# Long convolution of a decoder layer: products added in pairs before the fold, the kernel row split before it is expanded, squares moved to ScalarE

### What does this kernel compute?

```python
def _L0_xattn_ref(k, v, q, ssm_kernel, D, head_dim):   # k = v = context, q = x
    B, HD, L = k.shape
    H = HD // head_dim
    fft_size = 2 * L
    ...
    kv = jnp.einsum('bhil,bhjl->bijhl', k_, v_)
    kv_f = jnp.fft.rfft(kv, n=fft_size)
    kernel_f = jnp.fft.rfft(ssm_kernel, n=fft_size)
    y = jnp.fft.irfft(kv_f * kernel_f, n=fft_size)[..., :L]
    out = y + kv * D[None, None, None, :, None]
    out = jnp.einsum('bijhl,bhil->bjhl', out, q_)
    ...
x = _layernorm(x + _L0_xattn_ref(ctx_2048, ctx_2048, x, L0_xattn_ssm_kernel, L0_xattn_D, 8), axis=-1)
```

### Which lines change?

The five products that `terms` writes to `c_za` keep their shapes, but the first four are added in two pairs on VectorE (`halve`, one addition for two chunks), so that a fold transposes six tiles instead of eight; a fold waits for the sum of its two chunks. `c_residual` moves from the end of VectorE's turn to a place between `terms_first` and the first `halve`. The three products with six instructions for `c_zb` become five instructions. The kernel row is split into high and low parts once, on 32 partitions, and both are expanded by DMA into rings of four; the matrix splits of each head on ScalarE and GpSimd go. ScalarE computes the squares of the context that GpSimd computed.

```diff
             def load_context(h, u, r):
                 wait(sp, c_kvd, h - 3)
+                wait(sp, c_sq, h - 3)
                 sp.dma_start(c_kT[:, u % 4].rearrange("p c w -> p (c w)"),
                              ctxT[bass.ds(h, 1)].rearrange("o p w -> (o p) w")).then_inc(ck_in[u % 4], 16)
-                wait(sp, c_gld, h - 3)
-                sp.dma_start(c_g[:, u % 4, :], hankel[bass.ds(h, 1)].rearrange("o m s -> (o m) s")
-                             ).then_inc(cg_in[u % 4], 16)
+                wait(sp, c_y, (h - 3) * 4)
+                for dst, rows in ((c_gh, hankel[0]), (c_gl, hankel[1])):
+                    sp.dma_start(dst[:, u % 4, :].bitcast(F32), rows[bass.ds(h, 1)].rearrange("o m s -> (o m) s")
+                                 ).then_inc(cg_in[u % 4], 16)
...
             def fold(h, u, c):
 
-                pe.wait_ge(c_z, h * 4 + (c + 1))
+                pe.wait_ge(c_s, h * 2 + (c // 2 + 1))
                 if c == 0:
                     wait(pe, c_ad, h - 1)
                 acc = ps[:, 6 + u % 2, c * P:(c + 1) * P]
-                terms = [c_za[:, c, d] for d in range(ND)]
+                terms = [c_za[:, c, d] for d in (0, 1, ND - 1)]
                 terms += [c_zb[:, c, d] for d in range(ND - 2)]
...
-            def g_high(h, u, r):
-                act.wait_ge(cg_in[u % 4], (r * 2 + u // 4 + 1) * 16)
-                wait(act, c_y, (h - 1) * 4)
-                nc.scalar.activation(c_gh[:, u % 2], c_g[:, u % 4], ACT.Copy).then_inc(c_ghd, 1)
...
+            def squares(h, u, r):
+                act.wait_ge(ck_in[u % 4], (r * 2 + u // 4 + 1) * 16)
+                wait(act, c_kvhd, h - 1)
+                wait(act, c_kvld, h - 1)
+                wait(act, c_kvlu, h - 1)
+                nc.scalar.activation(c_kv[:, u % 2, :, 0:W], c_kT[:, u % 4, :, 0:W], ACT.Square).then_inc(c_sq, 1)
...
             pipelined(act, H, CR, [(copy_logits, 7), (but_first(kv_high), 1),
-                                    (but_first(g_high), 1), (copy_x2T, 6), (copy_q, 1), (c_normalise, 5)])
+                                    (copy_x2T, 6), (copy_q, 1), (c_normalise, 5), (but_first(squares), 0)])
...
-                for d in range(1, ND - 1):
-                    for a0, a1 in ((0, DH - d), (DH - d, DH)):
-                        to = (a0 + d) % DH * B
-                        last = nc.vector.tensor_tensor(zb[:, d - 1, to:to + (a1 - a0) * B],
-                                                       y[:, d // 2, d % 2, a0 * B:a1 * B], q[:, a0 * B:a1 * B], ALU.mult)
+                for a0, a1 in ((0, DH - 1), (DH - 1, DH)):
+                    to = (a0 + 1) % DH * B
+                    nc.vector.tensor_tensor(zb[:, 0, to:to + (a1 - a0) * B],
+                                            y[:, 0, 1, a0 * B:a1 * B], q[:, a0 * B:a1 * B], ALU.mult)
+
+                z2, y2 = zb[:, 1], y[:, 1]
+                for a0, n, to, apart in ((0, DH - 3, 2, W + B), (DH - 2, 2, 0, W + B), (DH - 3, 1, DH - 1, B)):
+                    last = nc.vector.tensor_tensor(
+                        bass.AP(z2.tensor, z2.offset + to * B, [list(z2.ap[0]), [apart, 2], [1, n * B]]),
+                        y2[:, :, a0 * B:(a0 + n) * B],
+                        q[:, a0 * B:(a0 + n) * B].unsqueeze(1).to_broadcast([P, 2, n * B]), ALU.mult)
                 last.then_inc(c_z, 1)
...
+            def halve(pair):
+                def run(h, u, r):
+                    dve.wait_ge(c_z, h * 4 + 2 * (pair + 1))
+                    za = c_za[:, 2 * pair:2 * pair + 2]
+                    nc.vector.tensor_tensor(za[:, :, 0:2], za[:, :, 0:2], za[:, :, 2:4], ALU.add).then_inc(c_s, 1)
+                return run
...
-            pipelined(dve, H, CR, [(kv_low, 1), (terms_first, 2), (terms_rest, 2), (c_residual, 3)])
+            pipelined(dve, H, CR, [(kv_low, 1), (terms_first, 2), (c_residual, 3), (halve(0), 2), (terms_rest, 2),
+                                   (halve(1), 2)])
...
-                for d, first, n in ((0, 0, 2), (2, KV_MID, 2)):
+                for d, first, n in ((1, W, 1), (2, KV_MID, 2)):
...
-            def g_low(h, u, r):
-                pool.wait_ge(c_ghd, h + 1)
-                wait(pool, c_y, (h - 1) * 4)
-                nc.gpsimd.tensor_tensor(c_gl[:, u % 2], c_g[:, u % 4], c_gh[:, u % 2].bitcast(F32), ALU.subtract
-                                        ).then_inc(c_gld, 1)
-
-            pipelined(pool, H, CR, [(kv_low_upper, 1), (g_low, 1), (other_products, 0),
+            pipelined(pool, H, CR, [(kv_low_upper, 1), (other_products, 0),
                                     (lambda h, u, r: scales(u, NSEG + h), 4)])
```

More of the change, by code:

```diff
@@ L89, in decoder_layer @@
     x1r = nc.dram_tensor("x1_reversed", (B * N, D), F32).ap()
-    krev = nc.dram_tensor("kernel_reversed", (H, KW), F32)
-    krev_rows = krev.ap()
-    hankel = bass.AP(krev, 0, [[KW, H], [1, P], [1, L]])
+    krev = [nc.dram_tensor(f"kernel_reversed_{part}", (H, KW), F32) for part in ("high", "low")]
+    hankel = [bass.AP(t, 0, [[KW, H], [1, P], [1, L]]) for t in krev]
     x2r = nc.dram_tensor("x2_rows", (NT * P, D), F32).ap()
@@ L124, in decoder_layer @@
         n_nb = keep("n_nb", [P, NV])
-        p_kern = keep("p_kern", [H, L])
         p_d = keep("p_d", [H, 1])
-        p_rev = keep("p_rev", [H, KW])
         r_slot = keep("r_slot", [P, TOPK, NT], U32)
@@ L136, in decoder_layer @@
         o_b = keep("o_b", [P, 8, D])
+        o_rows = o_b[0:H].rearrange("h u d -> h (u d)")
+        p_kern, p_rev = o_rows[:, 0:L], o_rows[:, L:L + KW]
+        p_hi, p_lo = (o_rows[:, at:at + KW].bitcast(F32R) for at in (L + KW, L + 2 * KW))
         r_l, r_q, r_o1, r_o2 = (keep(f"r_v{i}", [P, NT * E]) for i in range(4))
@@ L170, in decoder_layer @@
         c_xr = sbc("c_xr", [P, CR, D])
-        c_gl = sbc("c_gl", [P, 2, L], F32R)
+        c_kvl = sbc("c_kvl", [P, 2, NC, KV], F32R)
         c_qT = sbc("c_qT", [P, 2, NC, EXT * B])
@@ L179, in decoder_layer @@
         c_kvh = sbc("c_kvh", [P, 2, NC, KV], F32R)
-        c_kvl = sbc("c_kvl", [P, 2, NC, KV], F32R)
-        c_g = sbc("c_g", [P, 4, L])
-        c_gh = sbc("c_gh", [P, 2, L], F32R)
+        c_gh = sbc("c_gh", [P, 4, L], F32R)
+        c_gl = sbc("c_gl", [P, 4, L], F32R)
         c_kT = sbc("c_kT", [P, 4, NC, EXT * B])
@@ L251, in decoder_layer @@
         s_revd = sem("kernel_row_with_d")
+        s_khi, s_klo = sem("kernel_row_high"), sem("kernel_row_low")
         s_krev = sem("kernel_reversed_stored")
@@ L278, in decoder_layer @@
         c_qTp, c_qTs = sem("c_qT_in_psum"), sem("c_qT_copied")
-        c_ghd, c_gld = sem("c_g_high_done"), sem("c_g_low_done")
         c_kvd, c_kvhd, c_kvld = sem("c_kv_done"), sem("c_kv_high_done"), sem("c_kv_low_done")
@@ L283, in decoder_layer @@
         c_z = sem("c_terms_ready")
+        c_sq = sem("c_squares_done")
+        c_s = sem("c_terms_halved")
         c_o = sem("c_fold_done")
@@ L377, in load_context @@
                 wait(sp, c_kvd, h - 3)
+                wait(sp, c_sq, h - 3)
                 sp.dma_start(c_kT[:, u % 4].rearrange("p c w -> p (c w)"),
                              ctxT[bass.ds(h, 1)].rearrange("o p w -> (o p) w")).then_inc(ck_in[u % 4], 16)
-                wait(sp, c_gld, h - 3)
-                sp.dma_start(c_g[:, u % 4, :], hankel[bass.ds(h, 1)].rearrange("o m s -> (o m) s")
-                             ).then_inc(cg_in[u % 4], 16)
+                wait(sp, c_y, (h - 3) * 4)
+                for dst, rows in ((c_gh, hankel[0]), (c_gl, hankel[1])):
+                    sp.dma_start(dst[:, u % 4, :].bitcast(F32), rows[bass.ds(h, 1)].rearrange("o m s -> (o m) s")
+                                 ).then_inc(cg_in[u % 4], 16)
             def store_kernel(s, u, r):
                 if isinstance(s, int) and s == 0:
-                    sp.wait_ge(s_rev0, 1)
-                    sp.wait_ge(s_revd, 1)
-                    sp.dma_start(krev_rows, p_rev[:]).then_inc(s_krev, 16)
+                    sp.wait_ge(s_khi, 1)
+                    sp.dma_start(krev[0].ap(), p_hi.bitcast(F32)).then_inc(s_krev, 16)
+                    sp.wait_ge(s_klo, 1)
+                    sp.dma_start(krev[1].ap(), p_lo.bitcast(F32)).then_inc(s_krev, 16)
             def load_ahead(s, u, r):
@@ L394, in load_ahead @@
                     if h == 0:
-                        sp.wait_ge(s_krev, 16)
+                        sp.wait_ge(s_krev, 32)
                     load_context(h, h, 0)
-            pipelined(sp, NSEG, AR, [(load, 0), (load_constants, 5), (store_kernel, 7), (store, 8), (load_ahead, 8)])
+            pipelined(sp, NSEG, AR, [(load, 0), (load_constants, 5), (store, 8), (store_kernel, 7), (load_ahead, 8)])
             for u in range(4):
@@ L557, in conv @@
                         for a, b in ((c_gh, c_kvh), (c_gh, c_kvl), (c_gl, c_kvh)):
-                            last = nc.tensor.matmul(acc, a[:, u % 2, g], b[:, u % 2, m, lo:hi],
+                            last = nc.tensor.matmul(acc, a[:, u % 4, g], b[:, u % 2, m, lo:hi],
```

(25 more changed lines are left out.)

### Where does the old version spend its time?

One profiled execution on the slowest core, in us unless ns is written; L12 is line 12 of the kernel. 1 busy time (PEld: TensorE's weight loads), 2 busy tenths in 40 slices (PEclk: granted clock), 3 DMA queues, 4 the chain that ended last, 5 costly groups with the idle time before them and its releaser, 6 DMA issues.

```text
span 1480.3 us, 27143 instructions
## 1 busy us (share of the span) xinstructions
PE 1245.0 (84%) x8584; PEld 1105.9 (75%) x8585; DVE 781.3 (53%) x2085; ACT 476.3 (32%) x807; POOL 843.9 (57%) x587
## 2 busy tenths in 40 slices
PE   7888599999999999759999999579999999994000
PEld 6877599999999999747888888468888888883000
DVE  6999377776776777585233233652233222322672
ACT  4555323333333333222121221123333333331122
POOL 4556688888788788225632234747477755003771
PEclk9999699999999999869999999889999999997555
DMA  5444423322222220204533334444546543334884
GB/s 177 115 113 140 137 65 97 96 81 84 93 78 89 94 75 15 78 15 183 221 143 120 128 128 170 157 142 157 193 158 229 189 151 113 106 106 154 280 316 143
DMA packets 89281, 197.36 MB, mean 133 GB/s; under 512 B 10785, under 2 KB 10785, under 8 KB 89201
## 3 DMA queue, kind: packets, MB, share of 16 engines
q1 hardware_dynamic: 66416, 125.00, 26.1%
q0 software_dynamic: 18432, 62.93, 12.3%
q10 hardware_dynamic: 4352, 8.39, 1.7%
HBM read 120.69 MB, written 75.58 MB: 133 GB/s over the span
## 4 chain that ended last, share of the span: by engine, by line
PE 70%; DVE 13%; DMA 5%; issue 4%; POOL 4%; ACT 2%; ACTq 1%; DVEq 0%; SPq 0%; POOLq 0%
PE ps L673 22%; PE ps L558 16%; PE ps L625 11%; PE ps L572 7%; PE ps L640 6%; DMA out<-o_y 5%; PE ps L663 2%; PE ps L518 2%; PE ps L545 2%; POOL o_g L1328 2%; DVE a_x L885 2%; DVE a_max L865 1%; DVE n_st L887 1%; DVE a_sum L872 1%; PE ps L655 1%
## 5 line engine op out<-in xcount | busy, mean ns | idle before, releaser
L673 PE MATMUL ps<-e_ws,e_xTh 128*128 x640 | 208.9, 408 | 23.0 <-DVE e_h L1131 10.8
L558 PE MATMUL ps<-c_kvh,c_gh 128*128 128x256 f32 (+1 forms) x640 | 202.2, 316 | 9.9 <-issue 6.1
L558 PE MATMUL ps<-c_kvl,c_gh 128*128 128x256 f32 (+1 forms) x640 | 191.4, 299 | 0.0
L558 PE MATMUL ps<-c_kvh,c_gl 128*128 128x256 f32 (+1 forms) x640 | 191.2, 299 | 0.0
L1225 POOL TENSOR_TENSOR c_kvl<-c_kv,c_kvh 128x1152 fp32r<-128x1152 f32 x32 | 120.7, 3773 | 74.0 <-ACT c_kvh L738 70.0
L1262 POOL DMA_INDIRECT sorted_rows<-m_x,r_slot x64 | 64.1, 1001 | 157.6 <-DMA m_x<-x_rows 115.1
L1292 POOL TENSOR_TENSOR e_ws<-e_w,one 128x3072 fp32r<-128x3072 f32 x16 | 84.9, 5308 | 118.5 <-PE ps L673 88.7
L673 PEld LDWEIGHTS ps<-e_ws,e_xTh 128*128 128x128 f32 x640 | 116.8, 192 | 46.2 <-issue 25.1
L1205 POOL TENSOR_TENSOR c_kv<-c_kT 128x1024 f32<-128x1024 f32 x64 | 143.8, 2272 | 0.0
L1328 POOL DMA_INDIRECT o_g<-sorted_results,r_slot x64 | 65.8, 1028 | 127.3 <-SPq L332 108.7
L558 PEld LDWEIGHTS ps<-c_kvh,c_gh 128*128 128x128 f32 x640 | 123.3, 193 | 11.3 <-issue 6.5
(11 more groups left out here) (184 smaller groups left out, 2855.6 us busy)
## 6 DMA issues: line engine op xcount, KB each, us to landing
e_x<-sorted_rows SPq DMA_DIRECT2D x80, 256.0 KB, 2.7
sorted_results<-e_y SPq DMA_DIRECT2D x80, 256.0 KB, 2.0
c_kT<-in_ctx SPq DMA_DIRECT2D x32, 384.0 KB, 3.2
a_x<-in_x SPq DMA_DIRECT2D x64, 128.0 KB
x_reversed<-a_x SPq DMA_DIRECT2D x64, 128.0 KB, 2.3
c_g<-kernel_reversed SPq DMA_DIRECT2D x32, 256.0 KB, 3.8
c_xr<-x_reversed SPq DMA_DIRECT2D x32, 256.0 KB
x_rows<-c_n SPq DMA_DIRECT2D x32, 256.0 KB, 2.1
```

The lines of the kernel that those rows point to most:

```text
L558: last = nc.tensor.matmul(acc, a[:, u % 2, g], b[:, u % 2, m, lo:hi], start=(n == 0), stop=(n == 3 * (NC - c) - 1))
L673: last = nc.tensor.matmul(bank, a[:, c * P:(c + 1) * P], b, start=(n == 0), stop=(n == 3 * rows - 1))
```

### How long did it take before?

| | |
|---|---|
| time, median of 3 runs | 1486.72 us (1485.27 to 1486.78) |
| the profiled execution: time, span | 1481.93 us, 1480.3 us |
| TensorE (PE) busy, share of the span | 1245.0 us, 84% |
| VectorE (DVE), ScalarE (ACT), GpSimd (POOL) busy | 781.3, 476.3, 843.9 us |
| busy from 407 to 444 us, inside the convolution | PE 37.00 of 37.00, DVE 26.04, ACT 13.77, POOL 30.95; granted clock 1.00 |
| products on POOL, mean of one | 2274 ns (1024 columns, two a head), 734 ns (256 columns) |
| low part of the kernel matrix on POOL, mean of one | 1383 ns |
| high part of the kernel matrix on ACT, mean of one | 613 ns |

### What did the forecast say?

The prediction took TensorE, never idle in the convolution, as the bound, with the new wait outweighing the shorter fold: 1486.7 + 8 over the heads - 1.5 at the convolution's start, about 1493 us; 8 times in 10 between 1476 and 1508.

### What happened to the run time?

Change in run time: +1.9%.

| | before | after |
|---|---|---|
| time, median | 1485.99 us (1482.2 to 1486.78, 4 runs) | 1512.69 us (1511.63 to 1515.63, 4 runs) |
| ratio, 95% interval | | 1.0192 (1.0177 to 1.0208) |
| span of the profiled execution | 1480.3 us | 1513.9 us |
| first and last copy of a head's transposed query on ScalarE | 176.19, 590.55 us | 187.62, 618.17 us |
| interval of these copies, most heads | 13.25 us | 13.84 us |

The kernel is slower by 26.7 us. Up to the first query copy the profile of after is 11.4 us behind; between the first and the last, it loses 16.2 us more (430.55 against 414.36). What follows the last copy took from 889.5 to 895.7 us in the profiles of this study with no change there, so the 6 us that the two spans differ by beyond that are not counted as an effect.

What follows compares the result with a forecast made beforehand.

Steps and rivals of the forecast that it cites:

- The price of splitting the kernel row: Convolution start: GpSimd, free of the 1.4 us kernel split ahead of the first head, may give back 1 or 2 us.
- TensorE waits for the first sum behind the terms and the whole residual step: Fold of chunk 0, each head: sum ready 4.2 us after chunk 1's convolution, TensorE idle 1.1 us, period 0.25 us longer.
- What the shorter fold gives back: TensorE's four folds per head: six tiles take about 0.65 us against 0.87, giving back 0.87 us a head, 28 us over 32.
- The way to the other side, the wait shrinking to half: Fold of chunk 0: addition and residual step overlap better, 0.3 us a head stay as gain, time about 1476 us.
- A longer wait, in which TensorE also loses clock: Fold of chunk 0: a longer wait, with idle TensorE losing clock too, would bring the time over 1500 us.

### Why was the prediction wrong?

The prediction said slower, 1493 us with a range up to 1508; the kernel took 1512.69 us. The main cause of the slowdown is the place of the pair sum: TensorE's fold now waits for it, and on VectorE it stands behind a chunk's terms and the whole residual step. With the sums taken out and the folds back at eight tiles, and the kernel row split early enough in both, the interval from head to head went back from 13.84 to the 13.25 us of before and the time from 1503.7 to 1481.8 us, so the sums cost 21.8 us, net of what the shorter fold gives back. The second cause is the kernel row, which is split too late in the attention: with its split three turns earlier the time fell from 1512.7 to 1503.7 us, 9.0 us. Their sum of 30.8, less the 4.7 us that the rest of the change gains, gives 26.1 of the 26.7 us measured. Each of these differences is uncertain by some us (the 1503.7 us alone by 6, by the interval of its ratio), so that they meet so closely is partly luck.

- **The price of splitting the kernel row: this step failed.** The forecast said that what leaves GpSimd and ScalarE is off the path, and counted a gain of 1 or 2 us at the start of the convolution. It looked at what left these engines in the heads, and put what came into the attention for it at nothing. The high and low parts of the row are made in turn 7 of ScalarE and VectorE, and the in-order load queue waits for them with the load of segment 8 behind it: the load went out at 37.94 instead of 28.18 us, and TensorE stood 7.2 us. The convolution's first query copy came 11.4 us later, where 1 or 2 us earlier were forecast. With the split three turns earlier, 7.2 of the 11.4 us went and the time fell by 9.0 us, more than the 4.7 us from the forecast range to the measured time. The other 4.3 us of the first copy's delay stayed, with a lower granted clock at the attention's end; their cause is open.
- **TensorE waits for the first sum behind the terms and the whole residual step: right as a mechanism, mis-sized.** The chain showed just these three steps in this order. Forecast were a sum that is ready 4.2 us after chunk 1's convolution, a stand of 1.1 us and a net loss of 0.25 us a head; measured were 4.37 us, 1.27 us and 0.59 us. The residual step took 1.8 us where 1.93 were counted, but two terms were too small. The sum was taken as 0.69 us, from instructions of 512 columns with one operand in PSUM, which took at most 0.69 us in every kernel here; the sum reads both from SBUF, and on the chain it took 0.92 us, held by a GpSimd product. And the fold was counted at 0.65 us, its share where it overlaps the work before it; behind a wait it counts 0.87. So 8 us over the convolution were forecast and 16.2 measured between the first and the last query copy.
- **What the shorter fold gives back, 0.87 us a head: right.** Six tiles took 0.66 us for 0.87 with eight, and once nothing held VectorE up, the interval was 12.38 us, 13.25 less 0.87.
- **The way to the other side, the wait shrinking to half: it did not happen**, and moving the residual step alone did not bring it either. With the residual step at the end of VectorE's turn the interval only fell to 13.76 us, since VectorE then met GpSimd on the low part of the products, 3.72 us for 1.36. With GpSimd made to wait there until VectorE is done, and the row split earlier, the kernel took 1467.4 us, 1.4% under the kernel before. The loss was in the order of steps, not in the idea of adding before the fold.
- **A longer wait, in which TensorE also loses clock, for a time over 1500 us: not in the heads.** The time came over 1500 us, but from 407 to 481 us the granted clock was 1.00. The stand that went with a lower clock was the one in the attention.

### What carries over to other kernels?

Work moved to an engine with idle time lands on a chain, not on an average: VectorE was busy 10.8 of 13.85 us a head in the kernel after and 10.9 of 12.39 us in the fastest one, which has the same sums, the residual step last and GpSimd's half after VectorE's. When a per-head job becomes a job done once, look at which in-order queue now waits for it and what stands behind it there. Before placing a VectorE instruction that reads two SBUF operands on the path, see in the timeline what GpSimd does in that microsecond, and let the engine with slack go second.

### What did the hardware show?

- **GpSimd and VectorE hold each other up on two SBUF operands, and the one that begins first goes first.** VectorE's subtraction of two SBUF operands took 1.36 us where it began first and 3.72 us where GpSimd's began 0.17 us before it; the addition of 512 columns took 0.69 us free and 2.65 us beside a GpSimd product of 1024 columns, ending 0.5 us after it. The other way round GpSimd pays: its half took 2.67 us alone and 3.86 beginning 0.04 us after VectorE's. VectorE's terms, with one operand in PSUM, show no such stretch (0.67 to 0.69 us over all 128 in the kernel with the row split earlier). The Trainium skill's page "SBUF — State Buffer", section "Who interferes with whom", says that a VectorE instruction with two SBUF inputs contends with GpSimd's reads, and that "Issue order, not op shape, decides who blocks"; the traces agree, with these numbers.
- **A wait costs more than its length: the overlap on both sides of it goes too.** Six transposes begin 0.16 us before the work ahead of them ends, and add 0.66 us; behind a stand of 1.27 us they add 0.87, with 0.87 us from first start to last end for 0.82.
- **A wait in the attention also cost clock.** TensorE stood 7.2 us for segment 8, and from 40 to 60 us the granted clock was 0.71 on the mean: 0.50 (1.2 GHz) from 39 to 51 us, and 1.00 (2.4 GHz) from 54 us on. With the row split earlier, and in the kernel before, it was 1.00 from 40 to 60 us.
